# The last stage's sum over eight experts, on one engine or on three

**Profile.** How to read it: one execution, slowest core, us unless ns; L and a number is a source line. 1 busy time by engine, 2 the same in 40 slices (tenths; PEclk the granted TensorE clock), 3 DMA queues, 4 the chain that set the end, 5 groups by cost and what they waited for, 6 DMA issues and landing times. The chain is left out here.

```text
span 2587.9 us, 52645 instructions
## 1 busy us (share of the span) xinstructions
PE 1970.2 (76%) x17188; PEld 1283.6 (50%) x17188; DVE 1707.2 (66%) x4347; ACT 943.4 (36%) x1963; POOL 995.9 (38%) x1735
## 2 busy tenths in 40 slices
PE   2898877759999677777758789887777222599966
PEld 1555544446666344444447566676544111377642
DVE  2666657764445565656623699836677899588779
ACT  0443433332222344444434344441133344355521
POOL 3444331010000477777764344453211355344410
PEclk9999978859999799999989799999888555599969
DMA  4000000000000010000100000000000000000000
GB/s 130 2 0 0 1 2 1 0 1 1 0 0 30 2 28 19 18 18 19 27 19 1 12 1 0 1 0 33 1 1 0 1 0 0 1 1 0 1 5 28
DMA packets 23691, 25.95 MB, mean 10 GB/s; under 512 B 4704, under 2 KB 19488, under 8 KB 23456
## 3 DMA queue, kind: packets, MB, share of 16 engines
q1 hardware_dynamic: 23584, 24.58, 3.8%
HBM read 13.04 MB, written 2.10 MB: 6 GB/s over the span
## 5 line engine op out<-in xcount | busy, mean ns | idle before, releaser
L1002 DVE TENSOR_REDUCE negmax<-bank 128x2 f32<-128x512 f32 x256 | 164.3, 684 | 96.9 <-PE bank L1227 96.8
L1434 POOL TENSOR_TENSOR E<-E,recips 128x512 f32<-128x512 f32 x128 | 133.8, 1045 | 235.4 <-DVE recips L1393 235.2
L1090 POOL TENSOR_TENSOR prob<-prob 128x256 f32<-128x256 f32 x256 | 179.9, 734 | 0.0
L1149 ACT ACTIVATE prob<-bank 128x512 f32<-128x512 f32 x256 | 132.2, 603 | 121.5 <-PE bank L1250 121.4
L401 POOL TENSOR_SCALAR_AFFINE_SELECT prob<-prob 128x256 f32<-128x256 f32 x256 | 99.7, 406 | 194.4 <-ACT prob L441 194.2
L320 DVE TENSOR_REDUCE negmax<-bank 128x2 f32<-128x512 f32 (+1 forms) x192 | 122.9, 683 | 66.4 <-PE bank L502 66.4
L163 POOL TENSOR_SCALAR veps<-mv 128x2 f32<-128x2 f32 x160 | 35.3, 220 | 337.4 <-DVE mv L194 326.3
L1577 PE MATMUL bank<-KX,xT 128*128 128x512 f32 x256 | 144.6, 650 | 23.3 <-ACT KX L1488 17.9
L1084 POOL TENSOR_SCALAR_AFFINE_SELECT prob<-prob 128x256 f32<-128x256 f32 x256 | 98.6, 411 | 155.0 <-ACT prob L1149 150.7
L441 ACT ACTIVATE prob<-bank 128x384 f32<-128x384 f32 x256 | 106.3, 496 | 123.4 <-PE bank L528 123.4
L165 POOL TENSOR_TENSOR rstd<-veps,minus_half 128x2 f32<-128x2 f32 x192 | 136.8, 713 | 16.0
(11 more groups left out here) (346 smaller groups left out, 5232.9 us busy)
## 6 DMA issues: line engine op xcount, KB each, us to landing
shared<-recips SPq DMA_DIRECT2D x64, 128.0 KB, 3.2
out_x<-X SPq DMA_DIRECT2D x16, 128.0 KB, 1.8
row_tile<-in_rows SPq DMA_DIRECT2D x1, 1792.0 KB, 13.9
weights_first<-in_L_w SPq DMA_DIRECT2D x3, 512.0 KB, 5.8
sums<-Oraw SPq DMA_DIRECT2D x64, 16.0 KB, 1.7
ctxT<-in_ctxT SPq DMA_DIRECT2D x2, 256.0 KB, 9.7
weights_first<-in_L_w SPq DMA_DIRECT2D x2, 256.0 KB, 5.0
weights_second<-in_L_w SPq DMA_DIRECT2D x2, 256.0 KB, 3.1
```

Source lines behind the costliest of these rows:

```text
L1002: dve.tensor_reduce(negmax[:, qt, :].rearrange("p (g j) -> p g j", g=G)[:, g0:g0 + 2, 2 * jp + odd], two_groups(bank), AX_X, ALU.max, nega ...
L1090: pool.tensor_tensor(out=exps[:, 0:T], in0=exps[:, 0:T], in1=exps[:, T:2 * T], op=ALU.add).then_inc(s.summed, 1)
L1149: act.activation(prob[h % (2 * HG)][:, 0:512], SC[h % HG][:, :], ACT.Exp, scale=cfg.scale).then_inc(s.exp_done, 1)
L1434: pool.tensor_tensor(out=by_head(E[u]), in0=by_head(E[u]), in1=recips[u][:, :].unsqueeze(2).to_broadcast([P, HU, TC]), op=ALU.mult).then_i ...
```

**Starting point.**

| what | us |
|---|---|
| time, median of 3 runs | 2592.07 (2589.72 to 2598.88) |
| the profiled execution, its time | 2589.66 |
| the profiled execution, its span | 2587.9 |
| TensorE busy, whole span | 1970.2 (76%) |
| VectorE busy, whole span | 1707.2 (66%) |
| ScalarE busy, whole span | 943.4 (36%) |
| GpSimd busy, whole span | 995.9 (38%) |
| VectorE busy, 2520 to 2580 us | 18.55, 18.84 and 19.34 of each 20 |
| TensorE busy, 2520 to 2580 us | 14.74, 15.03 and 15.63 of each 20 |
| ScalarE busy, 2520 to 2580 us | 2.46 of each 20 |
| GpSimd busy, 2520 to 2580 us | 0 |

**Task.**

```python
logits = x @ router_w.T
probs = jax.nn.softmax(logits, axis=-1)
topk_vals, topk_idx = jax.lax.top_k(probs, K_TOP)
topk_w = topk_vals / (topk_vals.sum(-1, keepdims=True) + 1e-06)
expert_out = jnp.einsum('nh,eho->eno', x, expert_weights)
combined = jnp.take_along_axis(expert_out.transpose(1, 0, 2), topk_idx[:, :, None], axis=1)
...
out = ((combined + remap_bias) * weights).sum(axis=0)
...
x = x + _L3_ffn_ref(_layernorm(x, axis=-1), L3_ffn_router_w, L3_ffn_expert_weights)
```

**Change tried.** VectorE keeps experts 0 to 4. ScalarE scales experts 5 to 7 by their weights while it copies them from PSUM to a new buffer, `weighted`, and GpSimd makes the sum of residual and bias and adds the three scaled experts to it. VectorE waits for that sum and adds its five experts.

```diff
-    E = cfg.experts
+    E, OWN = cfg.experts, 5
+    REST = E - OWN
...
-                sp.wait_ge(s.summed_in, NT * E * (n + 1))
+                sp.wait_ge(s.summed_in, NT * OWN * (n + 1))
...
                 dve.wait_ge(s.weights_ready, n + 1)
-                last = dve.tensor_tensor(out=g.resb[p][:, :, :], in0=tokens(cfg.residual, n),
-                                         in1=gb.pn[p][:, :].unsqueeze(2).to_broadcast([P, NT, C]), op=ALU.add)
-                last.then_inc(s.started, 1)
-                dve.wait_ge(s.started, n + 1)
-                for e in range(E):
+                dve.wait_ge(s.added, (1 + REST) * (n + 1))
+                for e in range(OWN):
...
+        @block.gpsimd
+        def _(pool):
+            def body(n, p):
+                total = g.resb[p][:, :, :]
+                pool.wait_ge(s.weights_ready, n + 1)
+                pool.tensor_tensor(out=total, in0=tokens(cfg.residual, n),
+                                   in1=gb.pn[p][:, :].unsqueeze(2).to_broadcast([P, NT, C]), op=ALU.add
+                                   ).then_inc(s.added, 1)
+                for e in range(REST):
+                    pool.wait_ge(s.scaled, NT * (REST * n + e + 1))
+                    pool.wait_ge(s.added, (1 + REST) * n + e + 1)
+                    pool.tensor_tensor(out=total, in0=total, in1=weighted[p][:, e, :, :], op=ALU.add
+                                       ).then_inc(s.added, 1)
...
             def fetch(m, p):
 
                 if not isinstance(m, int) or m > 1:
-                    act.wait_ge(s.summed_in, NT * E * (m - 1))
+                    act.wait_ge(s.summed_in, NT * OWN * (m - 1))
...
-            per_batch(act, lambda: fetch(0, 0), lambda n, p: has(n, 1) and fetch(n + 1, 1 - p))
+            def weigh(n, p):
+                act.wait_ge(s.weights_ready, n + 1)
+                for e in range(REST):
+                    for t in range(NT):
+                        if e == 0:
+                            act.wait_ge(s.experts_full, 4 * n + 2 + t + 1)
+                        at = OWN + e
+                        act.activation(weighted[p][:, e, t, :], EX[p][2 * (at // 4) + t][:, (at % 4) * P:(at % 4 + 1) * P],
+                                       ACT.Copy, scale=gb.cn[p][:, t, at:at + 1]).then_inc(s.scaled, 1)
+
+            def body(n, p):
+                if has(n, 1):
+                    fetch(n + 1, 1 - p)
+                weigh(n, p)
+
+            per_batch(act, lambda: fetch(0, 0), body)
```

More of the change, by code:

```diff
@@ L2353, in routed_experts @@
 def routed_experts(nc, g, name, cfg, out):
-    E = cfg.experts
+    E, OWN = cfg.experts, 5
+    REST = E - OWN
     gb = g.gate
     with ExitStack() as ctx:
-        s = sem_space(nc, ctx, name, "x_ready weights_ready experts_full summed_in stored started")
+        s = sem_space(nc, ctx, name, "x_ready weights_ready experts_full scaled added summed_in stored")
+        weighted = [scratch(nc, ctx)[0](f"weighted{p}", [P, REST, NT, C]) for p in range(2)]
         EX = [g.bank[0:4], g.bank[4:8]]
@@ L2385, in body @@
                         if e:
-                            dve.wait_ge(s.summed_in, NT * (E * n + e - 1) + t + 1)
+                            dve.wait_ge(s.summed_in, NT * (OWN * n + e - 1) + t + 1)
                         acc = g.resb[p][:, t, :]
-                        dst = acc if e < E - 1 else tile_of(cfg.target, n, t)[:, 0, :]
+                        dst = acc if e < OWN - 1 else tile_of(cfg.target, n, t)[:, 0, :]
                         dve.scalar_tensor_tensor(out=dst, in0=EX[p][2 * (e // 4) + t][:, (e % 4) * P:(e % 4 + 1) * P],
@@ L2393, in _ @@
             per_batch(dve, lambda: None, body)
+        @block.gpsimd
[11 more added lines that the diff above has]
+                                       ).then_inc(s.added, 1)
+            per_batch(pool, lambda: None, body)
         @block.scalar
```

**Forecast.** VectorE bounds the last stage before; after, a serial ScalarE-GpSimd-VectorE chain takes 6.4 us a batch against 4.89. Fifteen batches add 23 us and the first batch about 4 us, giving 2619 us, range 2607 to 2633.

**Outcome.** Run time went up by 0.83%.

The changed kernel takes 2617.03 us, median of 4 runs (2612.87 to 2618.03), against 2593.03 us for the kernel before (median of its three earlier runs and one more, 2589.72 to 2598.88). The ratio is 1.0083 with a 95% interval of 1.0062 to 1.0104: slower by 24 us, or 0.8%. The profiled execution took 2616.61 us.

What follows compares the result with a forecast made beforehand.

Steps and rivals of the forecast that it cites:

- What bounded the kernel before: Last stage: VectorE bounds it, batches every 4.89 us; TensorE needs 3.70 us of each, with the next products ready.
- The chain's sum: Last stage, end of batch n-1 to end of batch n: ScalarE, GpSimd and VectorE in series, 6.4 us against 4.89.
- five hand-overs: Waits between engines within one batch's serial chain, estimated at 0.1 us each.
- the first pair of scaled copies: ScalarE in each batch's chain: about 0.5 us, each copy shorter than the 0.38 us of one twice as wide.
- GpSimd's base addition: Residual and bias sum of the next batch: falls into VectorE's part of the chain and costs nothing.
- The first batch: Start of the last stage: VectorE starts only after the scaling and additions, adding about 4 us.
- The last batch: End of the last stage: counted among fifteen batches, each 1.5 us longer.
- The sum over the stage: Whole last stage: 1.5 us more in fifteen batches, 23 us, plus about 4 us for the first batch.
- A lower TensorE clock stays hidden: Last stage's matmuls: a lower clock would not show, as products have more than a whole period to be ready.
- The other side: Last stage: GpSimd's part runs beside VectorE's previous batch, period about 4 us, time 2578 us; chance of faster 0.05.

**Why the prediction was right.**

The forecast was 2619 us, slower, and 2617.03 us was measured. **The main cause is order: the moved work was put in series with VectorE's, not beside it.** VectorE starts a batch only after GpSimd's additions of that batch; these need ScalarE's scaled copies; and ScalarE, in its program order, first does the next batch's fetch, which waits until VectorE has finished the batch before. In the trace the period grew from 4.89 to 6.62 us. With VectorE's wait for the additions taken away, and the same operations still running (the output then lacks experts 5 to 7), the period fell to 3.52 us and the kernel took 2570.95 us; the stage was 20 us shorter than before the change. With only ScalarE's two steps exchanged, the whole output computed, the period was 5.50 us and the kernel took 2608.78 us.

Point by point:

- *What bounded the kernel before.* VectorE, at 4.89 us a batch, was taken as the limit, with TensorE's 3.70 us behind it. Right: VectorE was busy 18.55 to 19.34 of each 20 us, and with part of its work moved and its wait for the additions taken away, the stage ran at 3.52 us a batch, close to the 3.44 us that TensorE needs (eight weight loads 0.43 us apart).
- *The chain's sum.* The forecast added up one batch's fetch, first scaled copies, additions and sums, and five hand-overs (the time from one engine's end to the next one's start) of 0.1 us: 6.4 us a batch; 6.62 was measured. The terms, each hand-over put to its place: fetch 0.61 against 0.52; the first pair of scaled copies with its hand-over 0.6 against 0.77, the one that was clearly mis-sized, since a copy of half the width, with a scale, took nearly as long as one without (368 ns against 380); three additions with the gaps between them 2.37 against 2.33; VectorE's sums 2.65 against 2.74; the hand-overs from GpSimd to VectorE and from VectorE to ScalarE 0.2 against 0.29. GpSimd's base addition (residual and bias sum of the next batch), put at nothing, did run beside VectorE's sums.
- *The first batch.* About 4 us more was forecast because VectorE no longer starts on the first banks. Measured from the first fetch to the last pair of sums of batch 0, 11.3 us against 7.7: 3.6 us more.
- *The last batch* was counted as one more full period. But no fetch stands ahead of its scaling, so the chain is cut by itself: its sums end 3.58 us after those of batch 14 (2607.72 to 2611.30), where 4.60 us were needed before, 1.0 us less. It shows, inside the changed kernel, what the order costs.
- *The sum over the stage.* 3.6 us, plus fourteen periods of 1.73 us (24.3 us), less 1.0 us, gives 26.9 us; the stage grew by 26.8 us. The forecast had 27 us: fifteen periods of 1.5 us more and 4 us for the first batch. The period was taken too short and the last batch too long, and that the two errors nearly cancelled was luck. The medians of the whole times are 24 us apart, with runs of one kernel differing by 5 to 9 us.
- *A lower TensorE clock stays hidden.* Right. The granted clock was 0.85 in the stage, against 1.00 before the change, and a batch's matmuls took 3.70 us at one time and 5.40 us at the next; the periods of two such neighbours were 6.64 and 6.65 us. TensorE's products were ready 3.0 us before ScalarE scaled them after the quick batch, and still 1.3 us before after the slow one.
- *Two thirds of the moved work moved back* (VectorE seven experts, one scaled and added elsewhere) gave 6.00 us a batch and a stage shorter by 8.5 us (2612.92 us for the kernel, which alone is within the spread of the runs). More work on VectorE, a shorter batch: in a serial chain a moved expert costs its addition, 0.78 us, and saves two sums, 0.53 us by their 0.265 us each, so 0.25 us more for each; measured were 0.31.
- *The other side.* If GpSimd's part ran beside VectorE's, about 4 us a batch and 2578 us were forecast. The waits as written ruled it out, and with the wait taken away 3.52 us and 2570.95 us were measured. The idea of the split thus may have room in this stage, some 20 us, but no kernel with the whole sum was run that reaches it: GpSimd's sum would still have to be added, at the end of VectorE's part instead of the beginning, with at least one more VectorE operation per batch.

The Trainium skill ("Perfetto Trace Analysis", section "Optimizing Scalar/DVE Operations") says that where VectorE is saturated, handing work to ScalarE or GpSimd may make sense, but that GpSimd and VectorE share an SBUF read port, so that it might not help between those two. The sharing cost nothing that these traces show: with VectorE's wait taken away, the two were busy 34.55 and 32.68 of 44 us side by side, and VectorE's sum took 342 ns, 343 before the change, and GpSimd's addition 725 ns, as in the changed kernel.

**What to carry to other kernels.**

Before work is taken from a full engine, follow the waits round one period: which engine starts after which, and does the last one release the first? If the helpers' result is needed at the start of the full engine's part, and the helpers can only start after that engine's previous part, their time is added and not hidden; the way out is to take the result in at the end, and to put no wait for the full engine ahead of the helpers' work in an in-order queue. Here the second alone, with only ScalarE's two steps exchanged, won back 1.12 us of the 1.73 us a batch; the first was not run with the whole sum. An engine that becomes less busy while the period grows is the sign to look for: here VectorE went from over 90% to 42% of its stage.

**What the runs showed of the hardware.**

- TensorE's clock. In the changed kernel's stage (granted clock 0.85) TensorE mostly paused 2.8 to 2.9 us before one batch and 1.1 to 1.5 us before the next; after the longer pause a batch took 5.1 to 5.4 us, with weight loads 0.85 us apart at first and 0.43 us later, and after the shorter one 3.70 us. The first two batches of the stage that came after a pause of 2.9 us still took 3.70 us. With one expert moved in place of three (granted clock 0.94) it paused 2.2 to 2.3 us before most batches, and every fourth took 5.4 us. With the scaling ahead of the fetch it paused 1.80 us before every batch, each took 3.70 us after the first, and the granted clock was 1.00 from 2524 to 2596 us. The Trainium skill ("TensorE: Matmul & The Clock Gate", section "What's actually happening") gives two levels, 1.2 and 2.4 GHz; the two spacings, one twice the other, agree.
- In this stage GpSimd's addition of 128x256 fp32 took 725 ns with two different inputs, and 612 to 613 ns where one input was a broadcast column or the two were the same tile. VectorE had done the addition with the broadcast column in 420 ns. The Trainium skill ("GPSIMD Engine Reference", section "Engine selection") calls GpSimd about twice as slow for two-input operations; here that addition was 1.46 times as slow.
- ScalarE's copy from PSUM with a scale took 368 ns at 128 columns, and six of them 1.64 us, 0.25 us apart. A copy without a scale, in earlier stages, took 380 ns at 256 columns: half the width, and the scale, made 12 ns of difference in the recorded duration.
